# Joint edge-sum and scan stage: weighing on ScalarE, an earlier row load, a power on GpSimd

**Trace summary.** The page is one execution under the profiler, slowest core; times in us unless marked ns, Lnnn a source line. Parts: engine busy times, 40 slices in busy tenths (PEclk is TensorE's granted clock), DMA queues, the critical chain, the costliest instruction groups (busy, mean ns, idle before and its releaser), DMA issues. The chain is left out here.

```text
span 10111.8 us, 161276 instructions
## 1 busy us (share of the span) xinstructions
PE 7042.4 (70%) x43215; PEld 5045.5 (50%) x43216; DVE 6593.5 (65%) x14670; ACT 3636.2 (36%) x13157; POOL 4219.7 (42%) x4224
## 2 busy tenths in 40 slices
PE   5577716777777769887477367777787786777294
PEld 3376704555555558653266234444444442555294
DVE  2399955776767757612399867887887786675122
ACT  2100005666666653210000056665665662221031
POOL 0111046777777750000210066666666663332303
PEclk8699958888888878776699788888888887887597
DMA  1432225444444430010122233333333332000265
GB/s 46 102 77 70 65 42 125 112 112 111 112 112 112 111 95 27 22 26 2 62 83 84 79 95 89 94 94 89 90 94 93 87 93 52 23 11 5 95 212 169
DMA packets 490383, 827.68 MB, mean 82 GB/s; under 512 B 156320, under 2 KB 290175, under 8 KB 489000
## 3 DMA queue, kind: packets, MB, share of 16 engines
q0 software_dynamic: 184672, 495.03, 18.5%
q1 hardware_dynamic: 276680, 300.84, 10.4%
q10 hardware_dynamic: 28576, 27.53, 0.8%
HBM read 717.47 MB, written 107.25 MB: 82 GB/s over the span
## 5 line engine op out<-in xcount | busy, mean ns | idle before, releaser
L1848 POOL DMA_INDIRECT agg_got<-table,step_src x1664 | 1703.0, 1023 | 872.2 <-issue 445.2
L1010 POOL DMA_INDIRECT agg_got<-table,step_src x1664 | 1631.5, 980 | 523.3 <-issue 429.6
L1028 ACT ACTIVATE agg_wx<-agg_got,edge 128x65 f32<-128x65 f32 x4992 | 1255.3, 336 | 780.0 <-DMA agg_got<-table,step_src 705.1
L2069 PE MATMUL pair<-agg_wx,agg_hot 128*128 128x260 f32 x3328 | 1065.0, 451 | 446.1 <-DVE agg_wx L1949 320.4
L1076 PE MATMUL pair<-agg_wx,agg_hot 128*128 128x260 f32 x3328 | 1047.7, 450 | 454.2 <-ACT agg_wx L1028 278.2
L1867 ACT ACTIVATE agg_wx<-agg_got,edge 128x65 f32<-128x65 f32 x4992 | 1227.8, 336 | 95.1 <-PE pair L2069 52.1
L486 PE MATMUL pair<-select_tab,select_hot 128*128 128x100 bf16 x18816 | 923.0, 208 | 466.5 <-DVE select_hot L543 466.4
L486 PEld LDWEIGHTS pair<-select_tab,select_hot 128*128 128x128 bf16 x18816 | 865.4, 97 | 535.9 <-issue 535.8
L2069 PEld LDWEIGHTS pair<-agg_wx,agg_hot 128*128 128x128 f32 x3328 | 663.7, 215 | 937.7 <-issue 555.8
L1076 PEld LDWEIGHTS pair<-agg_wx,agg_hot 128*128 128x128 f32 x3328 | 680.5, 220 | 673.3 <-ACT agg_wx L1028 456.0
L727 ACT ACTIVATE edge<-edge 128x6272 f32<-128x6272 f32 x2 | 10.9, 5429 | 1934.0 <-DVE edge L851 1934.0
(11 more groups left out here) (544 smaller groups left out, 12517.6 us busy)
## 6 DMA issues: line engine op xcount, KB each, us to landing
select_low<-lo_row SPq DMA_DIRECT2D x392, 256.0 KB, 3.1
exp_w<-in_e_w SPq DMA_DIRECT2D x105, 512.0 KB, 3.4
agg_got<-table,step_src POOLq DMA_INDIRECT x3328, 2.8
slot_x<-zeros ACTq DMA_DIRECT2D x1, 13440.0 KB, 66.8
exp_x<-slot_x SPq DMA_DIRECT2D x105, 128.0 KB
slot_y<-exp_y ACTq DMA_DIRECT2D x105, 128.0 KB, 2.6
table<-proj_t_tab SPq DMA_DIRECT2D x50, 130.0 KB, 1.9
agg<-start_rec SPq DMA_DIRECT2D x2, 3136.0 KB, 11.0
```

What stands on the lines that cost most here:

```text
L1010: pool.indirect_dma_start(rows(b["got"][:, step % U, :, :]), None, net.table, bass.IndirectOffsetOnAxis(ap=net.step_src[:, step:step + 1], ...
L1028: ins = act.activation(b["wx"][:, q % RING, i, h, :], b["got"][:, (2 * q + i) % U, h, :], ACT.Copy, scale=net.edge[:, bass.ds((it * PAIRS ...
L1848: pool.indirect_dma_start(rows(b["got"][:, step % U, :, :]), None, net.table, bass.IndirectOffsetOnAxis(ap=net.step_src[:, step:step + 1], ...
L2069: ins = pe.matmul(A[m % 2][:, 0:DW], b["hot"][:, m % RING, i, :], b["wx"][:, m % RING, i, :, :].rearrange("p h d -> p (h d)"), start=(i == ...
```

**Timings so far.**

- time, median of 3: 10,100.15 us
- the profiled execution's own time: 10,113.57 us
- its span in the trace: 10,111.8 us
- TensorE, VectorE busy: 70%, 65% of the span
- GpSimd, ScalarE busy: 42%, 36% of the span
- mean granted clock of TensorE: 0.832 of full speed
- chunks of the joint stage: from about 5,840 us to 8,640 us

**Task.**

```python
agg = jax.ops.segment_sum(proj[src] * attn[:, :, None], tgt, num_segments=n)   # 4 heads of 64

xc, z = jnp.split(xs @ in_proj_w.T, 2, axis=-1)          # xs = x[perm]
xc = jax.nn.silu(conv4(xc) + conv_b)
dbc = xc @ x_proj_w.T
dt = jax.nn.softplus(dbc[:, :16] @ dt_proj_w.T + dt_proj_b)
dA = jnp.exp(dt[:, :, None] * A)                         # 16 states
dBx = (dt * xc)[:, :, None] * Bm[:, None, :]
h = dA_t * h + dBx_t                                     # scan over the nodes
y = (h @ C_t + xc * D_param) * jax.nn.silu(z) @ out_proj_w.T
```

**Patch.** Three things: ScalarE weighs all four heads of each step; SyncE starts the load of chunk j+1 before it waits for the output of chunk j; and the reciprocal of the softplus is a power with exponent -1 on GpSimd, placed in its program ahead of the 33rd gather of a chunk, with a semaphore to it and one back. GpSimd no longer waits for VectorE's semaphore before it refills the ring.

```diff
-    A_HEADS = 3
+    DIVIDE = 16
...
-                with sp.Fori(0, CHUNKS) as j:
-
+                def load(j):
                     wait(net, sp, s["tr"], j + 1)
                     sp.dma_start(b["xs"][0:PART, :, :], net.sorted_x[...]).then_inc(s["xs_in"], 16)
+
+                def store(j):
                     wait(net, sp, s["yo"], j + 2)
                     sp.dma_start(net.mamba_y[...], yo[0:PART, :, :]).then_inc(s["y_out"], 16)
+
+                load(0)
+                with sp.Fori(0, CHUNKS - 1) as j:
+                    load(j + 1)
+                    store(j)
+                store(CHUNKS - 1)
...
             @block.gpsimd
             def _(pool):
+                def divide(j):
+
+                    pool.wait_ge(s["den_in"], j + 1)
+                    pool.tensor_tensor(tmp[3], tmp[3], b["minus"][:, :].to_broadcast([P, 2 * CHUNK]), ALU.pow).then_inc(s["den"], 1)
+
+                pool.memset(b["minus"][:, :], -1.0).then_inc(s["minus"], 1)
+                pool.wait_ge(s["minus"], 1)
+
                 for step in range(STEPS):
+                    if step % (2 * SHARE) == 2 * DIVIDE:
+                        divide(step // (2 * SHARE))
                     if step >= U and step % SET == 0:
                         pool.wait_ge(s["weighed"], step - U + SET)
-                        pool.wait_ge(s["hot"], (step - U + SET) // 2)
                     pool.indirect_dma_start(...).then_inc(landed[step // SET % SETS], 16)
+                divide(CHUNKS - 1)
...
                     for i in range(2):
-                        for h in range(A_HEADS):
+                        for h in range(H):
                             ins = act.activation(b["wx"][:, m % RING, i, h, :], ...)
...
                     dve.tensor_tensor(b["hot"][:, m % RING, :, :], ...,
-                                      ..., ALU.is_equal)
-                    arrived(dve, j, m)
-                    g = 2 * m % U
-                    dve.tensor_tensor(b["wx"][:, m % RING, :, A_HEADS:H, :], b["got"][:, g:g + 2, A_HEADS:H, :],
-                                      ..., ALU.mult).then_inc(s["hot"], 1)
+                                      ..., ALU.is_equal).then_inc(s["hot"], 1)
...
-                    dve.tensor_scalar(den, e, 2.0, None, ALU.add)
-                    dve.drain()
-                    dve.reciprocal(den, den)
+                    dve.tensor_scalar(den, e, 2.0, None, ALU.add).then_inc(s["den_in"], 1)
                     slot(10)
+                    wait(net, dve, s["den"], j + 1)
                     dve.tensor_tensor(e, e, den, ALU.mult)
```

More of the change, by code:

```diff
@@ L1796, in mamba_aggregate_stage @@
                   xsT=[2, CHUNK], raw=[2, CHUNK + 4], xc=[2, CHUNK], dt=[2, CHUNK], dtx=[2, CHUNK], z=[2, CHUNK], work=[5, 2 * CHUNK])
-        b.update(buffers(nc, c, name, got=[U, H, HW], hot=[RING, 2, P], wx=[RING, 2, H, HW], w_dt=[D], dbc=[CHUNK], hc=[2, 2, CHUNK], xs=[4, D]))
+        b.update(buffers(nc, c, name, got=[U, H, HW], hot=[RING, 2, P], wx=[RING, 2, H, HW], w_dt=[D], minus=[1], dbc=[CHUNK], hc=[2, 2, CHUNK], xs=[4, D]))
         where = c.enter_context(nc.sbuf_tensor(f"{name}_where", [1, SPAD // 2], I32))
@@ L1807, in mamba_aggregate_stage @@
         M, A = net.PS[0:6], net.PS[6:8]
-        names = ["w", "xs_in", "tr", "xsT", "in_mm", "raw", "conv", "silu", "x_mm", "dbc", "dt_mm", "sp_in", "sp_e", "dt_ready",
+        names = ["w", "xs_in", "tr", "xsT", "in_mm", "raw", "conv", "silu", "x_mm", "dbc", "dt_mm", "sp_in", "sp_e", "den_in", "den", "dt_ready",
                  "bc", "dA", "h_ready", "hc", "y_mm", "yz", "out_mm", "yo", "y_out", "z_ready", "neg", "halo", "x_back",
-                 "where_in"] + [f"gp_landed{i}" for i in range(SETS)] + ["gp_node_in", "weighed", "hot", "mm"]
+                 "where_in", "minus"] + [f"gp_landed{i}" for i in range(SETS)] + ["gp_node_in", "weighed", "hot", "mm"]
         with stage(nc, name, names) as (block, s):
@@ L1945, in prepare @@
                     dve.tensor_tensor(b["hot"][:, m % RING, :, :], net.const("iota").unsqueeze(1).to_broadcast([P, 2, P]),
-                                      net.step_dst[:, bass.ds(step, 2)].unsqueeze(2).to_broadcast([P, 2, P]), ALU.is_equal)
-                    arrived(dve, j, m)
-                    g = 2 * m % U
-                    dve.tensor_tensor(b["wx"][:, m % RING, :, A_HEADS:H, :], b["got"][:, g:g + 2, A_HEADS:H, :],
-                                      net.edge[:, bass.ds(step * H, 2 * H)].rearrange("p (i h) -> p i h", h=H)[:, :, A_HEADS:H].unsqueeze(3).to_broadcast([P, 2, H - A_HEADS, HW]),
-                                      ALU.mult).then_inc(s["hot"], 1)
+                                      net.step_dst[:, bass.ds(step, 2)].unsqueeze(2).to_broadcast([P, 2, P]), ALU.is_equal).then_inc(s["hot"], 1)
                 def chunk(j, paired):
```

**Forecast.** GpSimd's power and gathers bound each chunk: about 315 us, 118 more than 197.2, 13 times 1,534 us. With about 128 us for the last chunk, 10,100 + 1,534 + 128 = 11,762, say 11,760 us, range 11,500 to 11,960.

**After the run.** New time over old: 1.1804, so slower.

The kernel with the change takes 11,919.47 us, median of 4 runs (11,891.22 to 11,928.03), against 10,096.59 us before (4 runs): a ratio of 1.1804, 95% interval 1.1777 to 1.1832, or 1,823 us more. The forecast was 11,760 us in a range of 11,500 to 11,960.

The account below looks back on a forecast made before the run.

Parts of the forecast that it names:

- The power's price: GpSimd's power over 128x896: 158 ns a column, taken from 2 and 49 columns, makes 142 us a chunk; -1 costs what -0.5 costs.
- two sound reasons: Joint stage: VectorE waits for the 142 us power before the softplus polynomial, and GpSimd issues no gather meanwhile, only 16 buffered.
- The busiest engine: Joint stage, 197.2 us a chunk: VectorE is busiest, GpSimd close behind with 165 us for a chunk's 128 gathers.
- 142 + 165 us on GpSimd: Power plus 128 gathers with issue: a chunk takes at least 307 us on GpSimd.
- 8 us of waiting: GpSimd, per chunk: some 8 us where the ring of gathers is full or VectorE is behind, making about 315 us.
- The early load and the fourth head: Load removes up to 108.5 us, 7.8 a chunk; the head takes 18.4 us a chunk from VectorE, and ScalarE has room.
- the case of a cheap power: Power under about 10 us: load's 108 us and some 60 us of VectorE time come off, about 9,930 us; faster 0.12.
- The other side that was named: GpSimd's power takes a cheap path with exponent -1 or costs less per column on a wide tile; faster 0.12.

**Why the prediction came out as it did.**

**The main cause.** The slowdown is the time of one new instruction on GpSimd. The power over 128x896 takes 142.95 us, 14 of them 2,001 us. With the reciprocal back on VectorE and the rest of the change kept, the kernel took 9,916 instead of 11,919 us, 2,003 us less; with the power over half of the columns it took 10,934 us. The power stands in the same in-order program as the edge gathers. A gather with its issue takes 1.33 us there, 128 of them 169.7 us a chunk, and in this kernel no other engine's program issues them; so power and gathers add, and the chunk went from 197.2 to 326.8 us.

**The power's price: right.** The forecast took 158 ns a column from two narrow powers with exponent -0.5 elsewhere in the trace (743 ns for 2 columns, 8,185 ns for 49) and stretched it to 896 columns: 142 us. It measured 142.95, 159.5 ns a column. That -1 costs what -0.5 costs, and that a column is no cheaper on a tile 18 times as wide, were assumptions that no row of before could show; both came true, and half the columns took half the time (71.75 us). The instruction's name would have misled: an addition by the same opcode, over 256 columns, took 907 ns on GpSimd in this program.

```profile
L2223 POOL TENSOR_TENSOR fin_t_ysum<-fin_t_y,fin_t_xn 128x256 f32<-128x256 f32 x25 | 22.7, 907 | 0.0
```

That is 3.5 ns a column (907 / 256), and the power costs some 45 times as much. The Trainium skill, page "GPSIMD Engine Reference", section 3.1 (Elementwise — side-by-side cycle accounting), has an addition of 2,048 float32 columns there at 4,497 ns, by estimate 2.2 ns a column. The trace's 3.5 ns, on a much shorter instruction, is of the same order.

**What it acts through: two sound reasons that do not add.** The forecast gave two reasons why the power cannot be hidden: VectorE waits for it, and GpSimd gathers nothing meanwhile. In the first 13 chunks the second is enough: power and gathers fill 312.7 of GpSimd's 326.8 us, so doing away with VectorE's wait could have won 14.1 us a chunk at most. In the last chunk, which has no gathers, the first does it alone: VectorE waited 143.1 us for that power, where its own reciprocal had taken 5.75. With the same power on a scratch tile that nobody waits for, and the reciprocal back on VectorE, the kernel took 11,946 us, no less than the change itself; but two VectorE instructions, usually 1.05 us together, took 134.2 us beside one such power, so VectorE was not free there. What its wait alone would cost in the first 13 chunks, with the gathers untouched, was not tried. An estimate from the chunk without the power, 181.3 - 5.8 + 143 = 318 us, says that it could cost nearly as much.

**The busiest engine: misjudged, without harm to the sum.** The forecast called VectorE the busiest engine of the stage. With issue counted, GpSimd was already the fuller one before, 165 of 197.2 us a chunk against some 154 us of VectorE, an estimate from 155.7 busy us in 200 of that stage. The sum went by GpSimd all the same.

**The size: 159 us too low, in two terms.** The forecast had 142 + 165 us on GpSimd and 8 us of waiting, for which it named no row, 315 us a chunk; it is 326.8. The gathers cost 169.7 us, because one takes 1,057 ns instead of 1,023: 4.7 us. GpSimd's waits are 9.1 us for ScalarE to free the ring (118.8 / 13) and 5.0 us for the denominator, 14.1 instead of 8: 6 us. The power itself gave 1 us. Over 13 chunks the 11.8 us are 153 of the 159 us.

**The early load and the fourth head: right in direction, both mis-sized.** "Up to 108.5 us" for the load measured 92 us alone (ratio 0.991). For the case of a cheap power the forecast took off, beside the load, some 60 us of VectorE's time, which both the reciprocal and the fourth head would leave, and named 9,930 us. That case did not come about. The nearest run, the change with the reciprocal back on VectorE, took 9,916 us; there the fourth head on ScalarE, together with GpSimd's dropped wait for VectorE, gave 102 us although the reciprocal had not moved. So the closeness of the two times is luck: one term was too large and the other too small. ScalarE did have room, as assumed: with four heads and no power it still waited 130 us for gathered rows.

**The other side that was named**, a cheap power on a wide tile or with exponent -1, did not come about, by a factor of 14: it would have needed under about 10 us.

**What to carry to other kernels.**

Price an operation on an engine by the same operation on that engine, not by its opcode or its neighbours, and per column from two sizes; two narrow rows told this one to 1%, which a wider tile or another exponent could have upset. Before work is moved to an engine whose busy share looks low, add its share of one stage up: GpSimd showed 42% over the program, but in this stage gathers and issue took 165 of 197 us. On an engine that issues transfers in order, and has hardly any time to spare, every other instruction delays the data by its own length: here 142.95 us of power made a chunk 145.5 us longer than the same chunk without it (326.8 against 181.3).

**What the runs showed of the hardware that was not expected.**

While the power ran, some VectorE instructions started and did not end. With the same power on a scratch tile that nobody waits for, and VectorE taking its own reciprocal, VectorE's instructions in order of time, beside a power from 6204.14 to 6347.09 us (start us, us, what):

```profile
6203.42 0.63 DVE L2019 TENSOR_SCALAR X<-X 128x896 f32<-128x896 f32 x1 [0.35 <-ACT X L1920]
6204.14 5.75 DVE L2021 RECIPROCAL X<-X 128x896 f32<-128x896 f32 x1
6209.81 0.37 DVE L1982 TENSOR_TENSOR agg<-agg,pair 128x260 f32 x1
6210.37 76.19 DVE L1966 TENSOR_TENSOR agg_hot<-consts,step_dst 128x256 f32<-128x256 f32 x1 [0.19 <-issue]
6286.48 1.08 DVE L2023 TENSOR_TENSOR X<-X 128x896 f32<-128x896 f32 x1
6287.63 1.09 DVE L2025 TENSOR_TENSOR X<-X 128x896 f32<-128x896 f32 x1
...
6289.59 57.98 DVE L2027 TENSOR_SCALAR X<-X 128x896 f32<-128x896 f32 x1
6347.65 2.26 DVE L2030 SCALAR_TENSOR_TENSOR X<-X 128x896 f32<-128x896 f32 x2
```

The reciprocal and the addition of a product bank ran at their usual times. The one-hot instruction, with two inputs in SBUF and usually 0.43 us, took 76 us; it ended 82.4 us after the power's start. Then products with two SBUF inputs ran freely beside the same power, and a one-input instruction over 896 columns, usually 0.62 us, was held until the power's end. With the change as made, the one-hot instruction likewise ended 82.4 us after the power began (6204.26 + 81.99 against 6203.82). With a power over 448 columns no one-hot instruction was held (longest 499 ns), though one started 3.4 us after such a power did.

The Trainium skill, page "SBUF — State Buffer", section "SBUF: two separate sides", tells of a port pair that VectorE and GpSimd share as an exclusive lock, taken for a whole instruction, and names VectorE instructions with two SBUF inputs, or in a fast two-port mode, as those that need it. The trace agrees with it in part on which instructions are held: the one-hot instruction has two SBUF inputs, and the reciprocal and the bank's addition, with at most one, ran freely. That the held one-input instruction runs in such a two-port mode is not shown; only its 0.62 us, against 1.08 us for the products over the same 896 columns, speaks for it. The trace differs on how long: two-input instructions were let in after 82.4 of 142.95 us, and only the one-input instruction had to wait for the end. Why at 82.4 us, and why 448 columns held nothing, is open.

A busy time can thus be a wait: with the change the one-hot group's mean rose from 427 to 1,704 ns, and the page of the profile counts all of it as VectorE busy.
